# One sum per slot set instead of four, and a new order of the opening, in a recurrent cross-attention kernel

**Profile.** The page is one execution under the profiler, slowest core; times in us unless marked ns, Lnnn a source line. Parts: engine busy times, 40 slices in busy tenths (PEclk is TensorE's granted clock), DMA queues, the critical chain, the costliest instruction groups (busy, mean ns, idle before and its releaser), DMA issues. The chain is left out here.

```text
span 1034.1 us, 38119 instructions
## 1 busy us (share of the span) xinstructions
PE 865.8 (84%) x17686; PEld 698.9 (68%) x17686; DVE 590.7 (57%) x1000; ACT 359.8 (35%) x651; POOL 116.1 (11%) x354
## 2 busy tenths in 40 slices
PE   4578469988989989889989797876878758999997
PEld 1434468988989989889889797775447534444443
DVE  2656346685765856675857656335327754445543
ACT  2555423342524324434325312001347332332330
POOL 3020020302221211213021311010000000000000
PEclk9889769999999999999999999977898977999999
DMA  9728970056181362380560806031140002233201
GB/s 346 280 65 144 261 128 14 5 94 181 32 186 63 49 144 87 58 217 4 95 181 20 166 34 124 4 124 42 32 94 19 22 14 99 84 101 122 81 0 41
DMA packets 157734, 99.71 MB, mean 96 GB/s; under 512 B 128844, under 2 KB 141188, under 8 KB 154380
## 3 DMA queue, kind: packets, MB, share of 16 engines
q1 hardware_dynamic: 150720, 94.68, 35.5%
q10 hardware_dynamic: 6540, 2.63, 1.0%
q0 software_dynamic: 320, 0.03, 0.0%
HBM read 59.84 MB, written 2.88 MB: 61 GB/s over the span
## 5 line engine op out<-in xcount | busy, mean ns | idle before, releaser
L915 PE MATMUL gate<-hs,whhT 128*128 128x64 f16 x3456 | 113.9, 195 | 19.5 <-issue 19.5
L985 PEld LDWEIGHTS score<-qa,unit 128*128 128x128 f16 (+1 forms) x2496 | 121.2, 101 | 13.0 <-issue 13.0
L915 PEld LDWEIGHTS gate<-hs,whhT 128*128 128x128 f16 x3456 | 111.2, 99 | 26.8 <-issue 21.4
L985 PE MATMUL score<-qa,unit 128*128 128x64 f16 (+1 forms) x2496 | 122.7, 197 | 7.2 <-issue 5.8
L966 PE MATMUL score<-qa,ctxT 128*128 128x64 f16 x3744 | 119.8, 195 | 10.0 <-issue 5.9
L985 PE MATMUL score<-scratch,unit 128*128 128x64 f16 (+1 forms) x1248 | 121.0, 197 | 7.1 <-issue 7.1
L966 PEld LDWEIGHTS score<-qa,ctxT 128*128 128x128 f16 x3744 | 116.4, 99 | 11.5 <-issue 6.6
L915 PE MATMUL gate<-qa,Bt 128*128 128x64 f16 x3456 | 107.3, 194 | 15.2 <-DVE qa L746 15.2
L985 PEld LDWEIGHTS score<-scratch,unit 128*128 128x128 f16 (+1 forms) x1248 | 114.8, 101 | 2.5 <-issue 2.5
L915 PEld LDWEIGHTS gate<-qa,Bt 128*128 128x128 f16 x3456 | 104.8, 99 | 16.2 <-DVE qa L746 16.2
L1717 PE MATMUL e_hid<-e_xs,e_ws 128*128 128x512 f16 x480 | 109.9, 391 | 0.0
(11 more groups left out here) (230 smaller groups left out, 1315.4 us busy)
## 6 DMA issues: line engine op xcount, KB each, us to landing
unit<-in_ctx_dram SPq DMA_DIRECT2D x24, 1024.0 KB, 9.8
ctxT<-in_L_ffn_routed_w_dram SPq DMA_DIRECT2D x24, 512.0 KB, 3.9
ctxT<-in_L_xattn_gru_wih_dram SPq DMA_DIRECT2D x3, 1024.0 KB, 17.4
ctxT<-in_L_xattn_gru_whh_dram SPq DMA_DIRECT2D x1, 3072.0 KB, 25.7
ctxT<-in_L_attn_Wqkv_dram SPq DMA_DIRECT2D x12, 256.0 KB, 8.0
ctxT<-in_L_ffn_shared_w_dram SPq DMA_DIRECT2D x6, 512.0 KB, 7.5
tail<-in_ctx_dram SPq DMA_DIRECT2D x8, 130.0 KB
unit<-in_L_xattn_Wq_dram SPq DMA_DIRECT2D x1, 1024.0 KB, 5.7
```

Source lines behind the costliest of these rows:

```text
L915: mm = pe.matmul(dst[o], a, b, start=start, stop=True, skip_group_check=True)
L985: mm = pe.matmul(score[n][:, dc * K:(dc + 1) * K], a, q, start=first, stop=True, skip_group_check=True)
```

**Old kernel.**

- median of 3 runs: 1038.71 us
- the profiled execution's own time, and its span: 1035.87 us, 1034.1 us
- TensorE (PE) busy: 865.8 us, 84%
- VectorE (DVE) busy: 590.7 us, 57%
- ScalarE (ACT) busy: 359.8 us, 35%
- GpSimd (POOL) busy: 116.1 us, 11%

**Reference program.**

```python
x = x + xattn(layernorm(x), ctx)         # slots [8, 64, 512], ctx P [8, 1601, 512]
# xattn:
Pn = rmsnorm(P, input_norm_w)
k_proj, v_proj = Pn @ Wk.T, Pn @ Wv.T
for _ in range(3):
    sn = rmsnorm(slots, slot_norm_w)     # needs the sum of squares of each slot over 512 features
    scores = einsum('bkd,bmd->bkm', sn @ Wq.T, k_proj) * 512 ** -0.5
    attn = softmax(scores, axis=-2)      # over the 64 slots
    attn = attn / (attn.sum(-1, keepdims=True) + 1e-6)
    updates = einsum('bkm,bmd->bkd', attn, v_proj)
    slots = gru_cell(updates, slots, wih, whh, bih, bhh)
x = x + attention(layernorm(x))
x = x + mixture_of_experts(layernorm(x))
```

**Change tried.** The four chunks of squares are added on VectorE (`chunk_sums`), and TensorE then multiplies by ones once instead of four times. In the rounds, VectorE does `total_out(1)` ahead of lane 0's new slots, and the tiles of place "w3" later; two tiles of lane 0's scores move ahead of lane 1's sum of squares; the spans of context tiles per place shift. In the opening all engines' streams are reordered, and the last third of context 1 is loaded from GpSimd's queue.

```diff
--- before.py
+++ after.py
@@ -196,6 +196,7 @@
         rz = [scratch[:, n, 0:512] for n in range(2)]
         cand = [scratch[:, n, 512:768].rearrange("p (c k) -> p c k", c=DC) for n in range(2)]
         h_squared = cand
+        chunk_sum = [scratch[:, n, 768:832] for n in range(2)]
         diff = [scratch[:, n, 0:256].rearrange("p (c k) -> p c k", c=DC) for n in range(2)]
 
 
@@ -269,6 +270,7 @@
         stored = sems("stored")
         h_first, h_hi, h_sq, h_lo = sems("h_first"), sems("h_hi"), sems("h_sq"), sems("h_lo")
         sq_summed, q_done, q_split = sems("sq_summed"), sems("q_done"), sems("q_split")
+        chunks_summed = sems("chunks_summed")
         seeded, rooted, rows_seeded = sems("seeded"), sems("rooted"), sem("rows_seeded")
         scored, shifted, expd = sems("scored"), sems("shifted"), sems("expd")
         attn_f32, attn_hi, attn_lo, attn_summed = sems("attn_f32"), sems("attn_hi"), sems("attn_lo"), sems("attn_summed")
@@ -302,7 +304,7 @@
 
             k, m = divmod(r, 3)
             spans = ({"w2": (0, 2), "w3": (2, 4), "w7": (4, 8)}, {"w1": (8, 10), "w1b": (10, MT)},
-                     {"w1": (0, 1), "w1b": (1, 4), "w4": (4, 6), "w2": (6, 10), "w3": (10, MT)})[m]
+                     {"w1": (0, 2), "w1b": (2, 5), "w4": (5, 7), "w2": (7, 11), "w3": (11, MT)})[m]
             b = 2 * k + (1, 1, 2)[m]
             return (b, *spans.get(place, (0, 0))) if 1 < b < B else (b, 0, 0)
 
@@ -316,12 +318,12 @@
 
         @block.sync
         def _(sp):
-            def load_context(b, groups=(0, 1, 2), landed=None):
+            def load_context(b, groups=(0, 1, 2)):
                 n_rows = dram.ctx[b]
                 for j in groups:
                     dst = unit[b % 3][:, 8 * j + 2:8 * j + 10].rearrange("p s d -> p (s d)").bitcast(F32)
                     sp.dma_start(dst, n_rows[4 * P * j:4 * P * (j + 1), :].rearrange("(p t) d -> p (t d)", t=4))\
-                        .then_inc(landed or ctx_in[b % 3], 16)
+                        .then_inc(ctx_in[b % 3], 16)
 
             def load_tail(b):
                 sp.dma_start(tail[0:TAIL, :], dram.ctx[b][(MT - 1) * P:M, :]).then_inc(tail_in, 16)
@@ -371,7 +373,6 @@
                 sp.dma_start_transpose(whhT[:, first:end].rearrange("p a c m -> p (a c) m"),
                                        whh_halves[:, first:end].rearrange("p s d -> p (s d)")).then_inc(whh_turned[g], 16)
             sp.wait_ge(folded, NF)
-            load_context(1, (2,), late_in)
             load_context(2)
             for g in range(2):
                 sp.wait_ge(whh_turned[g], 16)
@@ -442,8 +443,11 @@
 
             norms(0)
             slot_root(0, 1)
+            pool.wait_ge(folded, NF)
+            pool.dma_start(unit[1][:, 18:HALVES].rearrange("p s d -> p (s d)").bitcast(F32),
+                           dram.ctx[1][8 * P:12 * P, :].rearrange("(p t) d -> p (t d)", t=4)).then_inc(late_in, 16)
+            slot_root(1, 1)
             norms(1)
-            slot_root(1, 1)
             slot_root(0, 2)
             for r in range(1, ROUNDS):
                 if r > 1:
@@ -610,16 +614,18 @@
                 high_tiles(0, min(2 * i, MT), min(2 * i + 2, MT))
                 if i >= GC // 2:
                     whh_high(2 * i - GC, 2 * i - GC + 2)
-                if i == 10:
+                    squared(1, i - GC // 2, i - GC // 2 + 1)
+                if i == 9:
                     exponentials(0, 1)
             act.wait_ge(h0_stored, 16)
             load_next(2)
+            squared(1, 6, 8)
             attn_high(0, 1)
-            squared(1, 0, MT)
-            high_tiles(1, 0, 5)
+            squared(1, 8, MT)
+            high_tiles(1, 0, 10)
             gates_out(0, 1)
-            high_tiles(1, 5, MT)
             slots_on(0, 1)
+            high_tiles(1, 10, MT)
             for r in range(1, ROUNDS):
                 one_round(r)
 
@@ -680,6 +686,12 @@
                 src = h[n] if (event - 1) % ITERS else first_of(2 * ((event - 1) // ITERS) + n)
                 dve.wait_ge(h_hi[n], event)
                 dve.tensor_tensor(hs[n][:, 1], src, hs[n][:, 0], ALU.subtract).then_inc(h_lo[n], 1)
+
+            def chunk_sums(n, event):
+                if event > ITERS * PAIRS:
+                    return
+                dve.wait_ge(h_sq[n], event)
+                dve.tensor_reduce(chunk_sum[n], h_squared[n].rearrange("p c k -> p k c"), AX, ALU.add).then_inc(chunks_summed[n], 1)
 
             def seed(n, step):
 
@@ -794,20 +806,23 @@
                 place(r, "w2")
                 if both:
                     candidate(0, r + 1)
+                inverted = total_out(1, r)
+                if both:
                     new_slots(0, r + 1)
                     slots_low(0, r + 2)
-                place(r, "w3")
-                inverted = total_out(1, r)
+                    chunk_sums(0, r + 2)
                 update_out(1, r, inverted)
                 if r + 2 < ROUNDS:
                     seed(0, r + 2)
                 row_norms(r, "w7")
+                place(r, "w3")
                 place(r, "w7")
                 if r + 2 < ROUNDS:
                     q_out(0, r + 2)
                 candidate(1, r)
                 new_slots(1, r)
                 slots_low(1, r + 1)
+                chunk_sums(1, r + 1)
 
             split_raw(0)
             split_raw(1)
@@ -828,9 +843,11 @@
                 n = st(dve.bn_aggr(e.mv[:, t], e.stats[:, t]))
             st.after(n)
             a_row(2)
+            a_row(3)
+            for t in range(4):
+                turned_block(t)
             normalise(dve, st, xr, xr, e.mv, ln_small, xn_ready)
-            a_row(3)
-            for t in range(8):
+            for t in range(4, 8):
                 turned_block(t)
             dve.wait_ge(bias_in, 8 * 16)
             st.after(st(dve.tensor_scalar(bias_hi, bias_rows, WS, None, ALU.mult)))
@@ -840,30 +857,33 @@
                                      ALU.subtract).then_inc(bias_out, 1)
             slots_low(0, 1)
             slots_low(1, 1)
+            chunk_sums(0, 1)
+            chunk_sums(1, 1)
             for t in range(8, GC):
                 turned_block(t)
             norms(0)
             seed(0, 1)
-            q_out(0, 1)
             for i in range(GC):
                 b_row(DC + i)
                 low_tiles(0, min(2 * i, MT), min(2 * i + 2, MT))
+                if i == 3:
+                    q_out(0, 1)
                 if i >= GC // 2:
                     whh_low(2 * i - GC, 2 * i - GC + 2)
-                if i == 10:
+                if i == 9:
                     softmax_shift(0, 1)
             softmax_norm(0, 1)
             attn_sums(0, 1)
             softmax_low(0, 1)
+            seed(1, 1)
+            update_out(0, 1, total_out(0, 1))
             norms(1)
-            low_tiles(1, 0, 3)
-            update_out(0, 1, total_out(0, 1))
-            low_tiles(1, 3, 5)
+            low_tiles(1, 0, 10)
             candidate(0, 1)
             new_slots(0, 1)
-            low_tiles(1, 5, MT)
             slots_low(0, 2)
-            seed(1, 1)
+            chunk_sums(0, 2)
+            low_tiles(1, 10, MT)
             seed(0, 2)
             q_out(0, 2)
             for r in range(1, ROUNDS):
@@ -918,11 +938,9 @@
 
             def slot_squares(n, step):
 
-                pe.wait_ge(h_sq[n], step)
-                for dc in range(DC):
-                    mm = pe.matmul(score[n][:, 448:512], c.ones32[:], h_squared[n][:, dc], start=(dc == 0), stop=True,
-                                   skip_group_check=True)
-                mm.then_inc(sq_summed[n], 1)
+                pe.wait_ge(chunks_summed[n], step)
+                pe.matmul(score[n][:, 448:512], c.ones32[:], chunk_sum[n], start=True, stop=True, skip_group_check=True)\
+                    .then_inc(sq_summed[n], 1)
 
             def query(n, step):
 
@@ -996,11 +1014,11 @@
                 both = r + 1 < ROUNDS
                 if both:
                     hidden_rz(0)
-                    scores(0, r + 1, 0, 4)
+                    scores(0, r + 1, 0, 6)
                 if r > 1:
                     slot_squares(1, r)
                 if both:
-                    scores(0, r + 1, 4, MT)
+                    scores(0, r + 1, 6, MT)
                 if r > 1:
                     query(1, r)
                 hidden_rz(1)
@@ -1036,8 +1054,10 @@
                 b_row(DC + i)
                 if i == 9:
                     scores(0, 1)
+            pe.wait_ge(folded_lo, NF)
+            slot_squares(1, 1)
+            query(1, 1)
             update(0, 1)
-            pe.wait_ge(folded_lo, NF)
             pe.wait_ge(bias_out, 2)
             pe.wait_ge(picks, 6)
             pe.wait_ge(whh_turned[0], 16)
@@ -1047,8 +1067,6 @@
             hidden(0, 7, 8)
             hidden_n(0)
             inputs(0, 1)
-            slot_squares(1, 1)
-            query(1, 1)
             slot_squares(0, 2)
             query(0, 2)
```

**Outcome.** Run time went down by 3.8%.

The changed kernel takes 998.44 us (median of 4 runs, 996.86 to 1000.72) against 1038.68 us (median of 4, 1036.05 to 1039.94): a ratio of 0.9617, 95% interval 0.9589 to 0.9646, 40 us less. The profiled execution took 999.63 us, with a span of 997.8 us.

The account below looks back on a forecast made before the run. It took TensorE to bound the rounds (busy 454 of 503 us) and waits from stream order to bound the opening: 1038.7 - 15 (rounds) - 22 (opening) = 1002 us, range 988 to 1019.

Parts of the forecast that it names:

- 15 us less in the rounds: Rounds: 22 of the 24 sums of squares lie there, each letting what follows begin about 0.7 us sooner, 15 us together.
- 22 us less in the opening: Opening: reordered streams shorten TensorE's waits for other engines, by 11, 5 and 6 us, together 22 us.
- a sum of squares at 0.7 us less: TensorE's sums of slot squares: 2 passes instead of 8, busy 0.41 us against 1.08 us, about 0.7 us sooner.
- a cost of a microsecond to lane 1 in three rounds: Rounds: tiles moved behind the gates' update may cost lane 1 a microsecond in three rounds.
- Lane 1's cover: Rounds, lane 1: two extra score tiles ahead of the sum should hide VectorE's added reduction; no separate size given.
- The other way that the forecast named: Rounds: chunk sums make TensorE wait 1 us in each of 22 sums, against 0.7 us saved; part of the 1045 us case.
- 11 us up to lane 0's first update: Early opening: q_out moved from ahead of VectorE's first b_row, softmax steps sooner; update from 109.7 to near 99 us.
- 5 us from the update's output moved ahead of the norms: Late opening: update_out ahead of the second context's norms removes most of the 5.70 us wait for qa, 5 us.
- 6 us from the slots moved ahead of the last tiles and lane 1's query done in a wait: Late opening: takes 6 us off the 6.88 us wait for squares and work beside it, if the late third comes sooner.
- The late third: Opening: loaded from GpSimd's queue, it no longer stands behind the transposes; ScalarE had sat idle for it until 119.5 us.
- The way to the other side that the forecast named: Opening: GpSimd's load, sharing DMA engines with transposes, lands late; ScalarE gives back 22 us; part of the 1045 us case.

**Why the prediction was right, and in which steps it wasn't.**

(Lane 0 is the even batch of a pair, one round ahead; lane 1 the odd one. Round 1 follows the opening.)

The forecast was 1002 us (988 to 1019), from 15 us less in the rounds and 22 us less in the opening. Measured: 998.4 us. The main cause is the new order of the opening: the first scores of round 1 begin at 130.48 us instead of 157.10, 26.6 us sooner, and with the old opening put back alone the kernel loses 2.4% of the old time, 25 us. The second is TensorE's shorter stream in the rounds, together with their new order: 14.9 us less busy in ten rounds, 13.7 us less time. The two add up to 40.3 us. That the medians differ by 40.2 us is in part luck: the two profiled executions differ by 36.3 us, as the changed kernel takes 4.0 us more behind these ten rounds. Its attention layer, which the change doesn't touch, took 94.9 us at a mean granted clock of 0.72, where it had taken 88.9 us at 0.80 (88 to 95 us over the eight traces). The forecast had no term for this, and whether the change has a part in it wasn't shown.

**The passes taken from TensorE.** The four chunks of the slots' squares are now added on VectorE, and TensorE multiplies once by ones instead of four times. The forecast priced a sum of squares at 0.7 us less, 22 of them at 15 us. This held in size: the 20 sums in the ten rounds are busy 13.1 us less, 0.66 us each. With 1.8 us less in the other products TensorE is busy 14.9 us less, of which 1.2 us went to new waits. It did not hold in its reason. It took the chunk sums for the gain and the new order of the round for a detail: a cover for the reduction, and a cost of a microsecond to lane 1 in three rounds. With the chunk sums and the old order of the rounds, those rounds take 474.3 us, no less than before (469.3): TensorE waits 10.1 us for lane 1's update and 8.9 us for the added chunks. With the new order and four products they take 474.1 us. With both, 455.6 us, and 454.2 to 458.9 us in four more kernels that keep both, so that the 5 us between 469.3 and 474 are within what equal rounds differ by. That the order serves the chunk sums fits the streams: between lane 1's update and its input products TensorE has only the squares and the query of lane 0 to do, the squares have become 0.7 us shorter, and VectorE's list ahead of the update's output has become one reduction longer (0.59 us); the new order puts the two or three context tiles of place "w3", 0.75 us each, behind that output. With the old order TensorE waited for lane 1's update in six of the ten rounds, and these are the six that have tiles in "w3". No run moved one of these pieces by itself.

**Lane 1's cover.** The forecast said that two more score tiles ahead of lane 1's sum hide VectorE's reduction. This held: in ten rounds lane 1's sum waits for it once, 0.72 us. With the old order, and four score tiles with it, it waits 7 times, 6.0 us. What the forecast left out is lane 0's sum, which has no such cover: it waits 4 times, 3.5 us. The other way that the forecast named, a wait of 1 us in each of the 22 sums, didn't come: 5 of 20 waited, 4.3 us in total.

**The early opening.** The forecast was 11 us up to lane 0's first update, from the query's output moved away from the head of VectorE's part of the folds (the products that combine weights) and from the softmax one step sooner. It was 15.5 us (94.18 instead of 109.71 us), so this term was too small by 4.5 us. Of the 15.5 us, 4.2 lie ahead of the first fold with transposed GRU weights, 6.1 are the shorter wait among the folds, 2.4 are products at a higher granted clock (the 120 behind that start are busy 26.2 instead of 28.6 us), and 2.9 come behind the folds. Two things were missed. The folds begin sooner: four of the transposed blocks that VectorE writes (`turned_block`) now stand ahead of the layer norm, TensorE's wait for the first of them ends at 35.36 instead of 40.27 us, and the first fold that needs them starts at 50.41 instead of 54.56 us; the forecast didn't speak of this part of the diff. And a wait costs more than its length: with only the query's output put back ahead of the folds, TensorE waited 6.83 us and then worked at a granted clock of 0.50, 1.2 GHz, and round 1 came 8.5 us later. The Trainium skill, page "TensorE: Matmul & The Clock Gate", Part 1, says that the clock of an idle array is gated to 1.2 GHz and released by activity; this trace agrees, 0.50 in the 3.24 us behind the wait and 0.95 over the 20 us after that.

**The late opening.** The forecast took 5 us from the update's output moved ahead of the norms and 6 us from the slots moved ahead of the last tiles and lane 1's query done in a wait. Together they were 11.1 us (26.6 less 15.5), but the split was wrong. The 5.70 us wait for the update's output did vanish, yet a 4.24 us wait for the transposed hidden weights took its place. Two chains now meet at lane 0's gates at 117.92 us, almost together: TensorE's, over those hidden weights, ends last, and ScalarE's, from the last third of context 1, which is loaded late, over its squares, the norms and ten tiles, ends 1.92 us sooner. Behind the gates the order of the slots counts: with the old order behind the folds put back alone, round 1 came 9.9 us later, the squares' 8.5 us and then a longer wait for GpSimd's root.

**The late third.** The forecast said that the last third of context 1 would come sooner from GpSimd's queue than from SyncE's, behind the transposes of the hidden weights. That it would come sooner out of its own queue was right: it is used at 101.82 us, with the load alone back in SyncE's queue at 108.63 us, and before the change at 119.48 us. With it back in SyncE's queue the gates began 4.8 us and round 1 5.0 us later. The forecast left out what the load does to the transposes: side by side with it they take 22.2 us. Without it they take 15.4 us, and TensorE's 4.24 us wait for them is gone. The Trainium skill, page "DMA: Bandwidth & Descriptors", section "SWDGE vs HWDGE vs iDMA", says that DMAs issued from GpSimd and from SyncE end at the same 16 engines; the stretched transposes agree with it. The way to the other side that the forecast named, this load holding ScalarE up until the opening's gain is lost, was real in kind (ScalarE waits 8.52 us for it) but small beside the 14.97 us that it waits with the load behind the transposes.

Left open, beside the attention layer's clock: with the four products or with the old order, TensorE's busy time in the rounds is 5.0 and 8.3 us longer than the passes explain, at a mean granted clock of 0.96 and 0.97 against 0.99 with both parts of the change (0.98 in the kernel before). Some of it can be the spread of equal rounds, up to 5 us; which waits bring the clock down there wasn't isolated.

**What to carry to other kernels.**

- An instruction taken from the busiest engine pays only if the others have their part ready sooner by as much: the chunk sums brought 13.7 us in ten rounds with the order changed beside them, and nothing with the old one. Test the parts of such a change apart and together before one of them is kept or thrown away.
- In an opening, look at each in-order stream for an item that waits for a long chain elsewhere (here VectorE's 6.45 us for GpSimd's root of the slots' sum of squares) while others' buffers wait behind it, and move it back to where its input has long been ready.
- A load in a second queue isn't free for the first queue's transfers: weigh the two chains where they meet (here TensorE's wait grew by 4.24 us, the late third came 6.8 us sooner, and the gates began 4.8 us sooner).
- Cut two traces at the same work, and look at what is left behind the last cut too: here the opening and ten rounds are 40.3 us shorter, and an untouched stage behind them is 6 us longer.

**What the runs showed of the hardware.**

- A 6.83 us wait of TensorE among folds was followed by 3.24 us at a granted clock of 0.50; round 1 began 8.5 us later than with a wait of 0.86 us.
- Two DMA transposes of 3 MB together took 15.4 us with nothing beside them from GpSimd's queue, and 22.2 us beside 1 MB from it, which itself was 14.3 us under way until it was used (87.52 to 101.82 us).
- VectorE's reduction over 4 chunks of 64, read with a stride, took 0.59 us for 256 elements a partition, against 0.42 us for an elementwise operation on as many.
- The attention layer took 88.9 us at a mean granted clock of 0.80 in one trace and 94.9 us at 0.72 in another, with the same code.
